# A selective-scan and mixture-of-experts kernel: TensorE at work during the parameter loads, two load queues, four PSUM banks for the first in_proj, VectorE for the first softplus sums

**Trace summary.** The page is one execution under the profiler, slowest core; times in us unless marked ns, Lnnn a source line. Parts: engine busy times, 40 slices in busy tenths (PEclk is TensorE's granted clock), DMA queues, the critical chain, the costliest instruction groups (busy, mean ns, idle before and its releaser), DMA issues.

```text
span 1166.7 us, 12225 instructions
## 1 busy us (share of the span) xinstructions
PE 922.5 (79%) x4049; PEld 502.5 (43%) x4049; DVE 590.3 (51%) x833; ACT 477.9 (41%) x853; POOL 590.1 (51%) x334
## 2 busy tenths in 40 slices
PE   5446636567889767889769995899999899997966
PEld 2144335454344454344455445444444443443432
DVE  2087977959657859667859754321212112111111
ACT  3556653765572765472765512322121212111111
POOL 0498799966497856487857650112121211122211
PEclk9568765668989857999969996899999999998988
DMA  9332434432322533323433628399999999999992
GB/s 322 110 126 73 145 110 145 145 120 83 111 86 95 178 134 108 110 78 104 144 114 137 226 99 318 146 340 394 395 401 390 400 399 391 392 390 401 384 318 28
DMA packets 68361, 250.50 MB, mean 215 GB/s; under 512 B 10522, under 2 KB 13094, under 8 KB 68044
## 3 DMA queue, kind: packets, MB, share of 16 engines
q1 hardware_dynamic: 56332, 226.14, 51.2%
q0 software_dynamic: 7744, 18.88, 6.6%
q10 hardware_dynamic: 4224, 4.72, 1.2%
HBM read 230.54 MB, written 19.17 MB: 214 GB/s over the span
## 4 chain that ended last, share of the span: by engine, by line
PE 45%; DMA 15%; DVE 13%; ACT 9%; issue 9%; POOL 8%; SPq 1%; POOLq 0%; DVEq 0%; ACTq 0%
PE ps L697 10%; PE ps L567 9%; PE ps L734 9%; DMA out_rows<-xn,idxs 5%; DMA arena<-xn_rows,idu 5%; PE ps L758 4%; POOL arena L1342 3%; PE ps L710 3%; DVE ps L1106 3%; DVE arena L1106 3%; DMA arena<-bc_rows 3%; DVE arena L1113 2%; POOL arena L1347 2%; PE ps L778 2%; ACT ps L919 2%
## 5 line engine op out<-in xcount | busy, mean ns | idle before, releaser
L567 PE MATMUL ps<-ident,arena 128*128 128x128 f32 (+2 forms) x1408 | 252.6, 336 | 153.2 <-POOL arena L1347 91.5
L567 PEld LDWEIGHTS ps<-ident,arena 128*128 128x128 f32 (+2 forms) x1408 | 215.8, 186 | 257.6 <-POOL arena L1347 105.3
L1342 POOL TENSOR_TENSOR arena<-arena 128x1024 f32<-128x1024 f32 x128 | 299.7, 2355 | 27.4 <-PE ps L567 15.0
L919 ACT ACTIVATE ps<-arena,An 128x511 f32<-128x511 f32 x256 | 165.8, 680 | 195.1 <-DVE ps L1114 150.9
L1106 DVE TENSOR_TENSOR_SCAN ps<-ps,arena 128x1024 f32<-128x1024 f32 x76 | 174.0, 2289 | 48.9 <-ACT ps L919 36.5
L1366 POOL DMA_INDIRECT out_rows<-xn,idxs x32 | 50.9, 1592 | 279.1 <-ACT xn L818 151.5
L1347 POOL TENSOR_TENSOR arena<-arena 128x1024 f32<-128x1024 f32 x52 | 122.3, 2352 | 117.1 <-DVE arena L1106 117.1
L697 PE MATMUL ps<-xnT,sw 128*128 128x512 f32 (+1 forms) x328 | 160.2, 629 | 8.7 <-ACT hs L818 8.7
L734 PE MATMUL ps<-arena 128*64 128x352 f32 x968 | 165.8, 480 | 0.0
L1106 DVE TENSOR_TENSOR_SCAN arena<-ps,arena 128x1024 f32<-128x1024 f32 x52 | 118.9, 2286 | 31.7 <-POOL arena L1342 29.0
L1246 DVE TENSOR_TENSOR arena<-arena,ps 128x352 f32<-128x352 f32 x32 | 16.7, 521 | 208.0 <-PE ps L734 208.0
(11 more groups left out here) (150 smaller groups left out, 936.4 us busy)
## 6 DMA issues: line engine op xcount, KB each, us to landing
arena<-bc_rows SPq DMA_DIRECT2D x128, 512.0 KB, 4.6
arena<-in_L_ffn_w_down SPq DMA_DIRECT2D x60, 768.0 KB, 20.5
arena<-in_L_ffn_w_gate SPq DMA_DIRECT2D x61, 704.0 KB, 20.6
arena<-in_L_ffn_w_up SPq DMA_DIRECT2D x60, 704.0 KB, 18.1
arena<-in_x SPq DMA_DIRECT2D x4, 1024.0 KB, 6.8
xn_rows<-xn ACTq DMA_DIRECT2D x4, 1024.0 KB, 4.5
out_rows<-arena SPq DMA_DIRECT2D x4, 1024.0 KB, 4.9
extra<-in_L_ffn_w_up SPq DMA_DIRECT2D x4, 704.0 KB
```

The costliest lines, as they stand in the source:

```text
L567: return nc.tensor.matmul(dst, src, ident[0:k, 0:k], is_transpose=True, **kw)
L919: a = nc.scalar.activation(ps[:, 2 * (c % 2) + n, 1:L], dt[k][:, 1:L], ACT.Exp, scale=An[:, k, NB * g + n:NB * g + n + 1])
L1342: G.tensor_tensor(R[c % RING], dtu[k][:, None, :].to_broadcast([P, NB, L]), Brep[n % REPS], ALU.mult)\
```

**Starting point.**

| what | us |
|---|---|
| median of three runs | 1169.33 (1167.05 to 1171.11) |
| the profiled execution's own time | 1168.47 |
| its span in the trace | 1166.7 |
| TensorE busy | 922.5 (79%) |
| VectorE, ScalarE, GpSimd busy | 590.3, 477.9, 590.1 |
| last parameter landed | 8.40 |
| first scan begins | 57.21 |

**Reference program.**

```
def xattn(ctx, z):                       # per batch: ctx 512x256, z = layernorm(x) 512x512
    u  = silu(causal_conv4(ctx @ in_proj_w.T) + conv_b)          # 512 channels x 512 tokens
    dt_low, B, C = split(u @ x_proj_w.T, [16, 16, 16])
    dt = softplus(dt_low @ dt_proj_w.T + dt_proj_b)
    for l in tokens:                     # 16 states per channel
        state = state * exp(dt[l] * -exp(A_log)) + dt[l] * u[l] * B[l]
        y[l]  = sum(state * C[l])
    return (y + D * u) * silu(z)

x = x + xattn(ctx_1024, layernorm(x))    # B = 4, L = 512, H = 512
h = layernorm(x)
p = softmax(h @ gate_w.T); top 6 of 64 experts, at most 64 tokens each
x = x + sum_k p_k * (silu(h Wg) * (h Wu)) Wd + (silu(h Sg) * (h Su)) Sd
```

**Change tried.**

- 44 transposes of the identity into bank 5, whose result is not read, stand on TensorE ahead of its wait for the parameters.
- Seven of the parameter loads are issued from ScalarE's queue. SyncE issues ctx, in_proj_w and gate_w, and then waits for all nine parameters before it issues the loads of x.
- ScalarE loads the table of silu right after the exponential of A_log.
- The first batch's four in_proj results go to banks 4, 5, 6 and 7.
- The x_proj matmul of chunk k waits for the silu of chunk k, not of all four.
- The softplus sums c, sp, dt and the product dtu of chunks 0 and 1 of batch 0 run on VectorE; all others stay on GpSimd.

```diff
+BYV = 2
+WARM = 44
@@ the list of parts
+        def sums_by(b, c):
+            return "dve" if b == 0 and c < BYV else "pool"
...
-                    t = grab(("inproj", b, k), t, 1.4)
+                    if b == 0:
+                        BANK["inproj", b, k] = 4 + k
+                    else:
+                        t = grab(("inproj", b, k), t, 1.4)
...
-                        add(r + 1.75, "pool", "c", b, k)
-                        add(r + 2.35, "pool", "sp", b, k)
-                        add(r + 2.75, "pool", "dt", b, k)
-                        add(r + 3.35, "pool", "dtu", b, k)
+                        add(r + 1.75, sums_by(b, k), "c", b, k)
+                        add(r + 2.35, sums_by(b, k), "sp", b, k)
+                        add(r + 2.75, sums_by(b, k), "dt", b, k)
+                        add(r + 3.35, sums_by(b, k), "dtu", b, k)
@@ one function for the sums, called by both engines
+        def softplus_sum(engine, E, kind, b, c):
+            i = DC * b + c
+            if i == BYV:
+                engine.wait_ge(s[{"c": "c_ready", "sp": "sum_add", "dt": "dt_ready", "dtu": "dtu_ready"}[kind]], i)
+            if kind == "c":
+                engine.wait_ge(s["wm_ready"], i + 1)
+                E.tensor_tensor(rest[c % 2], ex[c % 2], rest[c % 2], ALU.subtract).then_inc(s["c_ready"], 1)
+            elif kind == "sp":
+                engine.wait_ge(s["c_ready"], i + 1)
+                engine.wait_ge(s["ln_ready"], i + 1)
+                E.tensor_tensor(rest[c % 2], dtu[c], rest[c % 2], ALU.add).then_inc(s["sum_add"], 1)
+            elif kind == "dt":
+                engine.wait_ge(s["sum_add"], i + 1)
+                engine.wait_ge(s["xdt_ready"], i + 1)
+                E.tensor_tensor(dt[c], dt[c], rest[c % 2], ALU.add).then_inc(s["dt_ready"], 1)
+            else:
+                engine.wait_ge(s["dt_ready"], i + 1)
+                engine.wait_ge(s["u_ready"], i + 1)
+                E.tensor_tensor(dtu[c], dt[c], u[c], ALU.mult).then_inc(s["dtu_ready"], 1)
@@ SyncE
             load(raw_win, in_proj_w.rearrange("(c p) d -> p c d", p=P), s["par_in"])
-            load(raw_xp, x_proj_w, s["par_in"])
...
-            load(An[:], A_log.rearrange("(c p) n -> p c n", p=P), s["par_in"])
             load(raw_gw, gate_w, s["par_in"])
+            sp.wait_ge(s["par_in"], 16 * 9)
             for j in range(XBS):
@@ TensorE
             pe.wait_ge(s["const"], 1)
+            for n in range(WARM):
+                transpose(ps[:, 5, 0:P], ident[:], start=True, stop=True)
             pe.wait_ge(s["par_in"], 16 * 9)
...
-                    pe.wait_ge(s["u_ready"], DC * (b + 1))
                     for k in range(DC):
+                        pe.wait_ge(s["u_ready"], DC * b + k + 1)
                         mm = nc.tensor.matmul(ps[0:DR + 2 * NS, bank, :], xpT[:, k, :], u[k],
@@ ScalarE
+            load(raw_xp, x_proj_w, s["par_in"])
...
+            load(An[:], A_log.rearrange("(c p) n -> p c n", p=P), s["par_in"])
             log_and_exp()
             act.wait_ge(s["par_in"], 16 * 9)
             nc.scalar.activation(An[:], An[:], ACT.Exp).then_inc(s["a_exp"], 1)
+            nc.scalar.preload_act_table_set("silu_and_others")
             act.wait_ge(s["pre_t"], 2)
@@ VectorE
+                elif kind in ("c", "sp", "dt", "dtu"):
+                    softplus_sum(dve, V, kind, b, c)
```

More of the change, by code:

```diff
@@ L828, in log_and_exp, with load @@
                 nc.scalar.preload_act_table_set("natural_log_exp_and_others")
+            def load(dst, src, sm):
+                nc.scalar.dma_start(dst, src).then_inc(sm, 16)
+            load(raw_xp, x_proj_w, s["par_in"])
+            load(raw_dtw, dt_proj_w.rearrange("(c p) r -> p c r", p=P), s["par_in"])
+            load(raw_vec[0:DC], conv_b.rearrange("(c p) -> c p", p=P), s["par_in"])
+            load(raw_vec[DC:2 * DC], dt_proj_b.rearrange("(c p) -> c p", p=P), s["par_in"])
+            load(raw_vec[2 * DC:3 * DC], D.rearrange("(c p) -> c p", p=P), s["par_in"])
+            load(cw[:], conv_w.rearrange("(c p) o k -> p c (o k)", p=P), s["par_in"])
+            load(An[:], A_log.rearrange("(c p) n -> p c n", p=P), s["par_in"])
             log_and_exp()
@@ L1310, in _ @@
             for kind, b, c in mine("pool"):
[L1311 to L1324, removed]
+                if kind in ("c", "sp", "dt", "dtu"):
+                    softplus_sum(pool, G, kind, b, c)
                 elif kind == "places":
@@ L1331, in _ @@
                     G.tensor_tensor(p8[:], p8[:], i8f[:], ALU.subtract).then_inc(s["z_ready"], 1)
[L1332 to L1335, removed]
                 elif kind == "dbu":
```

**Forecast.** The prediction took one chain in the first 62 us, up to GpSimd's first weighing, to bind: 4.0 (convolutions) + 5.0 (x_proj) + 4.9 (softplus) = 13.9 us off 1169.3, about 1155.5 us, range 1149.5 to 1161.

**After the run.** The edit saved 1.6% of the run time.

The changed kernel takes 1151.1 us (median of four runs, 1150.13 to 1152.88) against 1170.22 us for the kernel before, run beside it: a ratio of 0.9841, 95% interval 0.9815 to 0.9867. That is 15.6 to 21.6 us less, about 18.6 at the ratio itself. The forecast was 1155.5.

A forecast was written before the change was run, and what follows sets the result against it.

The forecast's parts named there:

- the opening chain: First 62 us: one chain from parameters to first scan steps binds, up to GpSimd's first weighing at 61.65 us.
- The convolutions end about 4.0 us earlier: Opening: in_proj begins about 1.5 us earlier, its first chunk is 1.8 shorter, and four banks remove the 0.67 gap between convolutions.
- Two queues bring the parameters to about 7 us: Start: the last parameter lands at about 7 us, but the 44 extra transposes hold TensorE to about 9.
- x_proj saves about 5 us: Opening: only the last chunk's matmuls follow the last silu; saves about 5 us at quick pace, 3.6 at slow; 5.0 taken.
- VectorE's sums save 4.9 us: Softplus: sums cost about 0.69 us on VectorE against 1.26 on GpSimd, and the first product overlaps them; 4.9 us saved.
- Sum 13.9: Whole opening: 4.0 for convolutions, 5.0 for x_proj and 4.9 for softplus, taken off 1169.3 us.
- what moves that instruction should move the end: Opening to end: GpSimd's first weighing sets the pace, so the 13.9 us saved before it come off the total.
- later clock changes: After the opening: no term of their own, allowed for only within the range 1149.5 to 1161 us.
- Its way to the other side: Second half of scans: TensorE more often at its lower clock loses some 17 us, giving about 1173; slower had chance 0.04.

**Why the prediction was right, and where its sum fell short.**

The prediction was 1155.5 us, range 1149.5 to 1161; 1151.1 was measured. The main cause is the one it named: the opening chain (parameters, in_proj, convolution, x_proj, softplus, first scan steps) sets when GpSimd's first multiplication by C (the first weighing) starts, and all that follows starts that much earlier. That weighing went from 61.65 to 48.55 us, and the start of the last scan from 705.22 to 692.36. It is shown by a delay: with 120 more transposes ahead of the parameters and nothing else altered, the weighing is back at 61.44 us and the time at 1168.22 against 1168.61 (ratio 0.9982, 0.9959 to 1.0004). Of a gain of about 18.6 us some 2.1 are left, with an interval from -0.5 to 4.8.

Point by point, in the profiled executions:

- *The convolutions end about 4.0 us earlier, as TensorE works at its full pace from the start and four banks let them follow one another.* 3.9 (30.46 to 26.57). With the transposes left out they ended at 29.20.
- *Two queues bring the parameters to about 7 us, but the transposes hold TensorE to about 9.* The parameters were in at 8.00 us, 0.4 earlier than before, and the transposes of the parameters began at 9.60. In this execution the second queue bought nothing: TensorE wasn't waiting for it. No run puts the single queue back by itself.
- *x_proj saves about 5 us at the quick pace, 3.6 at the slow one.* 4.5: its result is copied 8.4 us earlier, of which 3.9 are the convolutions'. The 5 were taken for a pace that TensorE keeps, and it didn't: behind a pause of 2.5 us the granted clock fell (0.68 over x_proj), and its eight instructions took 5.33 us, where two other executions without that fall (1.00) took 3.94 and 3.95. That 4.5 lie near the 5.0 is in part luck. With two banks and a single wait for all silus put back, the copy came 2.9 us later.
- *VectorE's sums save 4.9 us.* 4.7: from ScalarE's first softplus instruction (an Abs) to the first weighing it is 16.93 us, and 21.66 both before and with the sums put back on GpSimd.
- *Sum 13.9.* The opening gave 13.1.

The step that fell short is the passage from the opening to the end: "what moves that instruction should move the end", and by as much. The time fell by about 18.6 us (15.6 to 21.6), so 2.5 us at the least came on top of 13.1. In the two traces 3.8 us of the difference lie behind the last scan, at six pauses where TensorE waits for gathered rows. The greater part is the waits themselves, which add up to 24.85 us before and 21.50 after. The clock has a small part: at three of the pauses it falls to about half in one kernel and not in the other, and 32 matmuls then take 6.65 us instead of 4.95, but all six sets together take 37.06 us before and 36.57 after. The prediction put no term for these waits and allowed for later clock changes only in its range. Its way to the other side put a loss of 17 us into the scans, where the distance of the two traces ended at 12.86 us after 13.1, so that loss didn't come.

It isn't shown why those waits are shorter. Two sets of four executions of the changed kernel lay within 1150.1 to 1152.9, so for it the gain isn't scatter from one execution to the next. Two accounts are left. Either it hangs on the start, or the change shortened the experts' part for good by some 3 us: with the 120 transposes in front, the trace still took 458.2 us from the last scan to the end, against 461.5 before and 457.6 in the changed kernel, and the six waits were 21.95 us. The times with a delay don't decide it: with 60 more transposes instead of 120, and the first weighing at 55.14 us, 6.5 us of start were worth about 8 (5.1 to 11.0).

The parts can't be read off one execution each: leaving out the transposes ended the convolutions 2.6 us later but the weighing only 1.4, as x_proj kept the full pace in that execution. It did so too with the transposes in place and the sums on GpSimd, behind the same pause of 2.5 us, so whether the transposes have a part in where x_proj falls back isn't shown.

**What to carry to other kernels.**

Where one chain of work stands alone ahead of a steady pipeline, find the instruction at which the pipeline takes over and sum the terms to that instruction. A pure delay in front tells how much of the gain hangs on the start, but only down to the scatter of its runs, and a trace of the delayed kernel shows what stayed shorter. Transposes fed to TensorE while it would wait for its first data bought pace for what follows: the four in_proj chunks took 7.13 us with them and 8.99 without. A later pause can take it away again. Where TensorE has short pauses later on, their length and whether they cost clock can differ from kernel to kernel, so a forecast of this kernel needs some 5 us of room for that even where the order of its instructions is untouched.

**What the runs showed of the hardware.**

**Transposes alone bring TensorE to its full pace, at a point that varies.** The same 44 transposes took 7.89, 6.96, 7.33 and 7.27 us in four executions. In the trace of the changed kernel, TensorE alone (stretch, length, busy and count, PEclk, DMA share, GB/s):

```profile
3.80:5.80 2.00, 2.00 (x12) 1.00 1.04 310
5.80:7.80 2.00, 2.00 (x11) 1.00 0.53 81
7.80:9.80 2.00, 2.00 (x20) 1.00 0.26 60
```

and in that of the kernel with the sums on GpSimd:

```profile
3.80:5.80 2.00, 2.00 (x12) 1.00 1.08 320
5.80:7.80 2.00, 2.00 (x20) 1.00 0.59 87
```

Eleven or twelve in 2 us before the change of pace and twenty after it, but the column of the granted clock reads 1.00 throughout. So in these opening stretches it can't be trusted, and the pace is to be read from the spacing. That the point of change varies from run to run is also what the Trainium skill says (TensorE: Matmul & The Clock Gate, section "What's actually happening"), and these executions agree with 6.96 to 7.89 us. The Trainium skill says on the same page, in the section "Part 4: PE-mode transpose", that the full clock doesn't engage for transposes; here their pace rose from twelve to twenty in 2 us, and the measurement decides.

**A VectorE sum beside a GpSimd product waits for it.** In a second trace of the changed kernel the first product of dt\*u by B started late, behind the load of B, and ran into VectorE's first sum of chunk 1:

```profile
39.55 2.35 POOL L1364 TENSOR_TENSOR arena<-arena 128x1024 f32<-128x1024 f32 x1 [36.55 <-DMA arena<-bc_rows]
...
40.07 2.38 DVE L470 TENSOR_TENSOR arena<-arena 128x512 f32<-128x512 f32 x1 [2.10 <-ACT arena L937]
```

The sum takes 2.38 us instead of 0.69 and ends 0.55 us after the product does. In the first trace (product from 38.79 to 41.14, sum from 40.81) it took 0.88. The Trainium skill (SBUF — State Buffer, section "SBUF: two separate sides") says that a VectorE operation with two inputs in SBUF and a GpSimd operation that reads SBUF exclude each other for the length of an instruction; these two agree with that. The late product and the wait together cost the weighing about 1.5 us: 18.42 us from ScalarE's first softplus instruction instead of 16.93.
